# Attention in one transformer block: values held in 32-column strips, turned bands moving, denominators made by ones

### Which function is being tuned?

```python
disp = (x @ W_disp.T).reshape(Bx, Tx, NH, BD).transpose(0, 2, 1, 3)
val = (x @ W_val.T).reshape(Bx, Tx, NH, HS).transpose(0, 2, 1, 3)
...
strain = disp_win - disp[:, :, :, None, :]
fused = strain @ strain_fused_w.T + strain_fused_b
...
bond_logits = (gelu(bond_feats + pos_feat) @ bond_out_w.T)[..., 0]
damage = jax.nn.sigmoid((gelu(damage_feats) @ damage_out_w.T)[..., 0] + damage_out_b)
logits = bond_logits - damage * 10.0
logits = jnp.where(cmask, logits, -jnp.inf)
weights = jax.nn.softmax(logits, axis=-1)
out = jnp.einsum('bhtw,bhtwd->bhtd', weights, val_win)
out = out.transpose(0, 2, 1, 3).reshape(Bx, Tx, Cx)
return out @ c_proj_w.T
...
x = _layernorm(x + attention(x))
x = _layernorm(x + ffn(x))      # ffn: ternary weights, 256 -> 1024 -> 256, GELU
```

### Which lines change?

The weighing is turned round: 32 columns of the values (two heads) are stationary in one 32-column strip for each of four heads, and the turned band moves, 64 tokens at a time. The result has channels on partitions, tokens along the row. The denominators come from 32 columns of ones as stationary operand with the same moving band, in the same layout. So a group of four heads takes 8 products of 64 columns and 4 of 128, where it took 8 of 17 columns. VectorE takes the reciprocal of the denominators and multiplies, in two parts of two groups each; the transposes of the result and their copy are gone. Since each 32-row strip holds a wanted head and another one, the projection runs over four groups, each with a copy of the projection weights in which the other head's 16 rows are zero; VectorE makes the two copies once, at step 13. The results of the last block lie in two PSUM banks, one for each part. Many entries of the step tables are different.

```diff
-TANH_AT = (3, 6)
-COMBINE_AT = (4, 5)
-MASK_AT = (4, 6)
-
-EARLY_MAX_AT = 0
-MAX_AT = (5, 6, 6, 6)
-SUB_AT = (5, 6, 5, 7)
-EXP_AT = (7, 9, 8, 9)
-BAND_AT = ((11, 11, 11), (13, 13, 12), (14, 14, 13), (15, 15, 15))
-COPY_AT = ((13, 13, 11), (14, 14, 14), (15, 15, 14), (16, 16, 16))
-WEIGH_AT = ((14, 14, 14), (16, 15, 15), (17, 17, 16), (17, 17, 16))
+TANH_AT = (3, 11)
+COMBINE_AT = (4, 4)
+MASK_AT = (4, -2)
+
+EARLY_MAX_AT = 4
+MAX_AT = (5, 7, 6, 8)
+SUB_AT = (5, 6, 6, 1)
+EXP_AT = (7, 9, 8, 11)
+BAND_AT = ((11, 11, 13), (13, 13, 15), (14, 14, 15), (15, 15, 16))
+COPY_AT = ((13, 13, 14), (14, 14, 14), (15, 15, 14), (17, 16, 19))
+WEIGH_AT = ((13, 14, 15), (16, 15, 16), (16, 17, 18), (18, 17, 18))
 LAST_BAND_AT = (20, 21, 21, 21)
-LAST_COPY_AT = (17, 19, 21, 20)
-LAST_WEIGH_AT = (21, 21, 21, 22)
-ATTN_AT = (18, 18, 20, 28)
-TURN_ATTN_AT = (19, 18, 17, 25)
-ATTN_OUT_AT = (18, 19, 21, 28)
-RESIDUAL_AT = (19, 18, 17, 5)
-PROJECT_AT = (19, 19, 18, 28)
-STATS_AT = (21, 20, 26, 32)
-NORM_AT = (22, 21, 27, 34)
-TOKENS_AT = (24, 20, 23, 31)
-TOKENS_OUT_AT = (23, 22, 29, 37)
-HIDDEN_BIAS_AT = ((24, 23, 24, 24), (26, 23, 27, 24))
-HIDDEN_AT = ((25, 23, 28, 34), (26, 23, 28, 37), (26, 23, 28, 38), (26, 25, 30, 38))
-GELU_AT = ((26, 24, 25, 34), (27, 26, 26, 38))
-FEED_BIAS_AT = (26, 24, 30, 27)
-FEED_AT = ((26, 25, 34, 38), (26, 27, 35, 39))
-FEED_STATS_AT = (27, 27, 41, 39)
+LAST_COPY_AT = (23, 22, 24, 25)
+LAST_WEIGH_AT = (21, 21, 21, 21)
+ATTN_AT = ((16, 16, 18, 25), (18, 18, 21, 27))
+HALVES_AT = 13
+RESIDUAL_AT = (19, 18, 19, 24)
+PROJECT_AT = (20, 18, 19, 25)
+STATS_AT = (21, 20, 24, 29)
+NORM_AT = (22, 21, 29, 35)
+TOKENS_AT = (24, 23, 23, 30)
+TOKENS_OUT_AT = (23, 23, 33, 37)
+HIDDEN_BIAS_AT = ((24, 23, 25, 25), (24, 24, 31, 27))
+HIDDEN_AT = ((25, 24, 31, 31), (25, 24, 31, 31), (25, 24, 31, 36), (26, 24, 34, 37))
+GELU_AT = ((25, 24, 27, 37), (27, 27, 29, 38))
+FEED_BIAS_AT = (26, 25, 34, 25)
+FEED_AT = ((26, 25, 36, 37), (26, 27, 37, 38))
+FEED_STATS_AT = (27, 26, 39, 38)
 RESULT_AT = (30, 29, 45, 40)
 LAST = 40
 GELU_SET_AT = 14
-FILL_AT = {28: 5}
-DISP_AT = {1: 1, 2: 6, 3: 10}
-FEAT_AT = {0: 2, 1: 2, 2: 10, 3: 13}
+FILL_AT = {28: 1}
...
-        def weigh_bank(b):
-
-            return lt_ps if b == TB - 1 else sum_ps
+        def weigh_bank(b, part):
+
+            bank = (lt_ps, lg_ps[1])[part] if b == TB - 1 else sum_ps
+            return bank[:].rearrange("p (y n t) -> p y n t", y=2, t=P)
 
         def disp_bank(b):
             return turn_ps if b == 0 else sum_ps
 
-        def attention_bank(b):
-            return lg_ps[0][:] if b == TB - 1 else turn_ps[:]
-
         def project_bank(b):
-            return lg_ps[1][:] if b == TB - 1 else sum_ps[:]
+            return lg_ps[0][:] if b == TB - 1 else sum_ps[:]
 
...
-            def attention_out(b):
-                o = weigh_bank(b)[:, 0:NH * VW].rearrange("p (h d) -> p h d", d=VW)
-                dve.wait_ge(pv_done, HG * (b + 1))
-                nc.vector.reciprocal(rden[:], o[:, :, HS]).then_inc(den_done, 1)
-                dve.wait_ge(den_done, b + 1)
-                wait(dve, ot_full, b)
-                nc.vector.tensor_tensor(o_sb[:].rearrange("p (h d) -> p h d", d=HS), o[:, :, 0:HS],
-                                        rden[:].unsqueeze(2).to_broadcast([P, NH, HS]), ALU.mult).then_inc(o_norm, 1)
-
-            def attention_turned(b):
-                dve.wait_ge(ot_full, b + 1)
+            def attention_out(b, part):
+
+                heads = slice(2 * part, 2 * part + 2)
+                dve.wait_ge(pv_done, HG * b + 2 * part + 2)
                 wait(dve, cp_full, b)
-                nc.vector.tensor_copy(oT_sb[:].rearrange("p c t -> p (c t)"), attention_bank(b)[:, 0:C]).then_inc(ot_evac, 1)
+                weighted, total = weigh_bank(b, part)[:, 0, :, :], weigh_bank(b, part)[:, 1, :, :]
+                nc.vector.reciprocal(oT_sb[:, heads, :], total).then_inc(den_done, 1)
+                dve.wait_ge(den_done, 2 * b + part + 1)
+                nc.vector.tensor_tensor(oT_sb[:, heads, :], weighted, oT_sb[:, heads, :], ALU.mult).then_inc(o_norm, 1)
+
+            def projection_halves():
+
+                dve.wait_ge(ident_made, 1)
+                for a in range(2):
+                    nc.vector.tensor_reduce(half_rows[:, a:a + 1], ident[:].rearrange("p (j d) -> p j d", d=QUAD)[:, :, HS * a:HS * (a + 1)],
+                                            mybir.AxisListType.XY, ALU.add).then_inc(halves_made, 1)
+                dve.wait_ge(halves_made, 2)
+                dve.wait_ge(vp_in, 16)
+                dve.wait_ge(disp_evac, TB)
+                nc.vector.tensor_scalar(wd[:], cp, half_rows[:, 1:2], None, ALU.mult).then_inc(halves_made, 1)
+                dve.wait_ge(halves_made, 3)
+                nc.vector.tensor_scalar(cp, cp, half_rows[:, 0:1], None, ALU.mult).then_inc(halves_made, 1)
 
...
+                if step == HALVES_AT:
+                    projection_halves()
+                for part in range(2):
+                    if (b := due(step, ATTN_AT[part])) is not None:
+                        attention_out(b, part)
...
             def weigh_group(b, n, turned):
+
+                weighted, total = weigh_bank(b, n // 2)[:, 0, n % 2, :], weigh_bank(b, n // 2)[:, 1, n % 2, :]
+                for half in range(2):
+                    tokens = slice(W * half, W * (half + 1))
+                    for h in range(HPG):
+                        col = HS * (head_of(n, h) - n // 2)
+                        nc.tensor.matmul(weighted[QUAD * h:QUAD * (h + 1), tokens], V1[:, 2 * b + half, col:col + QUAD],
+                                         turned[:, h, tokens], start=True, stop=True)
                 for h in range(HPG):
-                    for half in range(2):
-                        head = head_of(n, h)
-                        col = head * VW
-                        ins = nc.tensor.matmul(weigh_bank(b)[W * half:W * (half + 1), col:col + VW],
-                                               turned[:, h, W * half:W * (half + 1)],
-                                               V1[:, 2 * b + half, head, :], start=True, stop=True)
+                    ins = nc.tensor.matmul(total[QUAD * h:QUAD * (h + 1), :], ones[:, 0:QUAD], turned[:, h, :],
+                                           start=True, stop=True)
                 ins.then_inc(pv_done, 1)
 
             def weigh_values(b, n):
                 pe.wait_ge(pt_evac, HG * b + n + 1)
                 if n == 0:
                     values_ready(b)
+                if n % 2 == 0:
                     pe.wait_ge(*sum_read[-1])
-                    sum_read.append((o_norm, b + 1))
+                    sum_read.append((o_norm, 2 * b + n // 2 + 1))
                 weigh_group(b, n, pt_sb[:, n % 2, :, :])
 
-            def turn_attention(b):
-                pe.wait_ge(o_norm, b + 1)
+            def project_residual(b):
                 if b == TB - 1:
                     pe.wait_ge(pt_act, HG // 2)
-                else:
-                    pe.wait_ge(*turn_read[-1])
-                    turn_read.append((ot_evac, b + 1))
-                for c in range(CC):
-                    ins = nc.tensor.transpose(attention_bank(b)[:, c * P:(c + 1) * P], o_sb[:, c * P:(c + 1) * P], ident[:])
-                ins.then_inc(ot_full, 1)
-
-            def project_residual(b):
-                if b == TB - 1:
-                    pe.wait_ge(lt_full, ALL // GRP)
                 else:
                     pe.wait_ge(*sum_read[-1])
                     sum_read.append((norm_done, 2 * b + 1))
@@ -1028,9 +1023,12 @@
                                      start=(c == 0), stop=False)
 
             def project_attention(b):
-                pe.wait_ge(ot_evac, b + 1)
-                for c in range(CC):
-                    ins = nc.tensor.matmul(project_bank(b)[:, 0:C], oT_sb[:, c, :], cp[:, c, :], start=False, stop=(c == CC - 1))
+                pe.wait_ge(halves_made, 4)
+                for n in range(HG):
+                    if n % 2 == 0:
+                        pe.wait_ge(o_norm, 2 * b + n // 2 + 1)
+                    ins = nc.tensor.matmul(project_bank(b)[:, 0:C], oT_sb[:, n, :], (cp, wd)[n // 2][:, n % 2, :], start=False,
+                                           stop=(n == HG - 1))
                 ins.then_inc(cp_full, 1)
 
...
```

More of the change, by code:

```diff
@@ L30 @@
 BAND = 2 * W
-VW = HS + 1
 PARTS = 2
@@ L78 @@
 GELU_SET_AT = 14
-FILL_AT = {28: 5}
-DISP_AT = {1: 1, 2: 6, 3: 10}
-FEAT_AT = {0: 2, 1: 2, 2: 10, 3: 13}
+FILL_AT = {28: 1}
+DISP_AT = {1: 0, 2: 8, 3: 10}
+FEAT_AT = {0: 0, 1: 1, 2: 10, 3: 13}
 FEAT_PARTS = ((1, 2), (2, 4))
-VALUES_AT = (16, 17, 20, 23)
-ABS_AT = (0, 1, 3, 5)
+VALUES_AT = (16, 19, 21, 23)
+ABS_AT = (0, 3, 4, 5)
 TOTAL_AT = 5
-TERN_AT = (10, 14, 15, 17, 20, 22, 26, 28, 30, 32, 33, 38)
+TERN_AT = (10, 15, 16, 19, 20, 22, 24, 28, 29, 32, 33, 42)
 DVE_HEADS = 9
@@ L134, in post_ln_block @@
         pt_sb = sb("pt_sb", P, 2, HPG, P)
[L135 to L138, removed]
```

(19 more changed lines are left out.)

### What did one profiled run look like?

The page is one execution under the profiler, slowest core; times in us unless marked ns, Lnnn a source line. Parts: engine busy times, 40 slices in busy tenths (PEclk is TensorE's granted clock), DMA queues, the critical chain, the costliest instruction groups (busy, mean ns, idle before and its releaser), DMA issues.

```text
span 208.9 us, 3653 instructions; the slowest of 8 cores (203.5 to 208.9 us)
## 1 busy us (share of the span) xinstructions
PE 163.7 (78%) x1310; PEld 91.4 (44%) x1310; DVE 147.4 (71%) x219; ACT 150.2 (72%) x120; POOL 146.1 (70%) x105
## 2 busy tenths in 40 slices
PE   7839696895963488869699979869994985998791
PEld 6715253331311033424149525415561443996691
DVE  3489779789999969998994499999601487006302
ACT  2159999979498999979999979897999504112020
POOL 6769999998989999996599699987990104001101
PEclk9975969579999589996969999987998899799999
DMA  5899559003999570000004600000335001270000
GB/s 127 234 295 355 155 117 174 5 17 103 189 199 189 137 219 8 5 0 3 0 2 99 214 0 28 5 2 0 89 67 151 25 3 37 64 201 3 25 0 25
DMA packets 15778, 18.66 MB, mean 89 GB/s; under 512 B 1456, under 2 KB 13968, under 8 KB 15760
## 3 DMA queue, kind: packets, MB, share of 16 engines
q1 hardware_dynamic: 15440, 18.12, 34.5%
q10 hardware_dynamic: 320, 0.31, 0.5%
HBM read 12.42 MB, written 5.51 MB: 86 GB/s over the span
## 4 chain that ended last, share of the span: by engine, by line
PE 36%; DVE 25%; issue 16%; ACT 8%; DMA 7%; POOL 4%; SPq 1%; DVEq 1%; POOLq 0%; ACTq 0%
PE lg_ps L941 14%; DVE ring L668 13%; ACT ring L453 4%; DVE lt_ps L660 3%; DMA band<-band_scratch 3%; PE now_ps L890 3%; PE sum_ps L1089 3%; PE sum_ps L873 2%; DMA wd<-dispT 2%; POOL E_ L611 2%; DMA band_scratch<-E_ 2%; PE sum_ps L996 2%; DVE now_ps L690 2%; POOL ring L600 2%; PE turn_ps L903 1%
## 5 line engine op out<-in xcount | busy, mean ns | idle before, releaser
L600 POOL TENSOR_TENSOR ring<-past,now 128x896 f32<-128x896 f32 (+7 forms) x64 | 125.2, 1999 | 2.7 <-ACT now L466 2.7
L453 ACT ACTIVATE ring<-ring,posb 128x2048 f32<-128x2048 f32 (+7 forms) x64 | 117.1, 1892 | 1.6 <-POOL ring L600 1.6
L668 DVE TENSOR_TENSOR ring<-past,now_ps 128x1152 f32<-128x1152 f32 (+7 forms) x64 | 80.5, 1277 | 6.2 <-PE now_ps L890 3.5
L941 PE MATMUL lg_ps<-ring,small 128*32 128x512 f32 (+14 forms) x512 | 70.6, 657 | 12.4 <-ACT ring L453 12.4
L615 POOL TENSOR_TENSOR rstd<-ve,minus_half 128x1 f32<-128x1 f32 x8 | 4.4, 553 | 38.8 <-DVE ve L774 38.8
L941 PEld LDWEIGHTS lg_ps<-ring,small 128*32 128x32 f32 x512 | 13.1, 118 | 41.1 <-ACT ring L453 19.0
L471 ACT ACTIVATE th<-lt_ps,half_bias 128x256 f32<-128x256 f32 x16 | 7.5, 468 | 15.9 <-DVE lt_ps L660 15.9
L611 POOL TENSOR_TENSOR E_<-logit,mx 128x1024 f32<-128x1024 f32 (+1 forms) x4 | 8.3, 2087 | 14.4 <-DVE mx L729 10.6
L660 DVE STREAM_TRANSPOSE lt_ps<-lg_ps 128x512 f32<-128x512 f32 x16 | 11.6, 725 | 0.3 <-PE lg_ps L941 0.3
L1089 PE MATMUL sum_ps<-w,hT 128*128 128x256 f32 x48 | 11.4, 384 | 0.1
L745 DVE COPY pt_sb<-now_ps 128x512 f32<-128x512 f32 x3 | 2.0, 683 | 11.6 <-PE now_ps L964 9.2
(11 more groups left out here) (154 smaller groups left out, 216.7 us busy)
## 6 DMA issues: line engine op xcount, KB each, us to landing
band<-band_scratch SPq DMA_DIRECT2D x8, 512.0 KB, 5.8
band_scratch<-E_ SPq DMA_DIRECT2D x4, 512.0 KB, 11.4
past<-features SPq DMA_DIRECT2D x4, 512.0 KB, 11.8
band_scratch<-E_ SPq DMA_DIRECT2D x32, 64.0 KB, 2.6
w<-w1T SPq DMA_DIRECT2D x1, 1024.0 KB, 8.3
w<-w2T SPq DMA_DIRECT2D x1, 1024.0 KB, 12.2
past<-features SPq DMA_DIRECT2D x4, 256.0 KB, 5.6
now<-features SPq DMA_DIRECT2D x4, 224.0 KB, 12.0
```

Source lines behind the costliest of these rows:

```text
L453: nc.scalar.activation(v, v, ACT.Gelu, bias=posb[:, u:u + 1]).then_inc(gelu_done, 1)
L600: nc.gpsimd.tensor_tensor(to, before, at, ALU.subtract).then_inc(diff_pool, 1)
L668: nc.vector.tensor_tensor(to, before, at, ALU.subtract).then_inc(diff_dve, 1)
L941: ins = nc.tensor.matmul(lg_ps[r % 2][32 * hg:32 * hg + 32, :].rearrange("p (h t) -> p h t", h=HPG)[:, :, lo:P], wlog[:, s, :], ring[:, g ...
```

### What were the times without the change?

| | value |
|---|---|
| time before, median of 2 runs | 209.33 us (208.55 to 210.12) |
| profiled execution, own time | 210.59 us |
| its span on the slowest core (cores: 203.5 to 208.9) | 208.9 us |
| VectorE (DVE) busy | 147.4 us, 71% |
| ScalarE (ACT) busy | 150.2 us, 72% |
| GpSimd (POOL) busy | 146.1 us, 70% |
| TensorE (PE) busy | 163.7 us, 78% |
| mean granted TensorE clock of that core | 0.900 |

### Did it help?

Slower: a run takes 12.0% more time than it did.

The changed kernel took 235.37 us (median of 11 runs, 232.43 to 238.12) beside 210.27 us for the kernel before (median of 10 runs, 207.57 to 212.83). The ratio is 1.1198, with a 95% interval of 1.1122 to 1.1275: 25 us slower. Ratios and their intervals use only executions in the faster of two states, so they need not equal the quotient of the medians. The profiled execution took 232.25 us itself; its spans were 225.0 to 230.5 us.

A forecast was written before the change was run, and what follows sets the result against it. Bound by the stages where VectorE and ScalarE build the logits, then a serial attention tail. Attention terms +2.0, +0.3, +1.5 and +1.5, less 1 us for placing, gave 209.3 + 4.3, about 213.5 us; range 208.2 to 217.5.

The forecast's parts named there:

- the whole attention: Attention of all four blocks: +2.0 us for block 0, +0.3 for block 1, +1.5 for block 2, +1.5 for the last.
- the new placing: Changed step tables: new placing of the operations may win back 1 us.
- VectorE in the full stage: Stretch 80 to 110 us: VectorE busy 29.10 of 30 us, added work paid nearly in full; +2.0 us for block 0.
- The length of one reciprocal: VectorE's division: 4 to 7 ns for each element, so 1.2 to 1.9 us for a reciprocal of 256.
- The stage of block 1: Attention of block 1: the change adds only 0.3 us.
- The tail: Serial stretch after the last unit, every attention step on the chain: +1.5 us for block 2, +1.5 for the last block.
- the last block's own chain: Last block, weighing to projection: 2.00 + 0.27 + 0.43 + 0.45 + 0.44 us becomes about 5.2, +1.5 with gaps saved.
- The added TensorE work: Weighing of four groups, 2.00 us before: the ones products add an estimated 0.5 us.

### Why was the prediction right in its direction and wrong in its size?

**The main cause.** The kernel became 25 us slower, and the largest share is the reciprocal of all 32,768 denominators of a part, 256 for each partition, eight times, where there had been 16 for each partition, four times. Eight reciprocals exceed eight copies of the same size by 8 x 1.31 = 10.5 us of VectorE. With the preparation of the weight copies left out, the kernel took 228.75 us with the reciprocals and 214.47 us with copies of the same size in their place: 14.3 us. Where the parts below say "with the reciprocals" and "with copies", they mean these two kernels. Walked from the kernel before, one part at a time, the ratios are:

| kernel | ratio | this part |
|---|---|---|
| before | 1 | |
| before, new step tables | 1.0174 | 1.7%, 3.6 us |
| and the turned weighing, with neither reciprocals nor preparation | 1.0240 | 0.7%, 1.4 us (the intervals overlap) |
| and the reciprocals | 1.0918 | 6.8%, 14.3 us |
| and the preparation: the changed kernel | 1.1198 | 2.8%, 5.9 us |

The shares hold for this order of taking them: with the preparation left in, copies for reciprocals gave back 12.4 us (235.37 to 222.94), and leaving out the preparation as well then gave back 8.5.

**The steps of the forecast that failed.** It put the whole attention at 2.0 + 0.3 + 1.5 + 1.5 = 5.3 us, and by the walk above it cost 14.3 + 1.4 = 15.7, of which the 1.4 lie within the noise; it credited the new placing with 1 us, and that cost 3.6; and it had no term for the preparation, which cost 5.9.

**The direction, and VectorE in the full stage: right, and the term too small.** The forecast was 213.5 us, slower, since VectorE was full and would pay for the reciprocals. For block 0 it counted 2.0 us, although its own figures, 3.8 us of VectorE where there had been 1.1, give 2.7, and it had called such work paid nearly in full. The second softmax was 2.5 us later by the reciprocals alone, measured against copies on the slowest core of each kernel; two reciprocals exceed two copies by 2.6.

**The length of one reciprocal: right.** From the reciprocal of 16 elements, 0.22 us, the forecast read 4 to 7 ns for each element, and 1.2 to 1.9 us for 256. It took 1.72 to 1.77 us; with 0.16 us fixed, that is 6.2 ns for each element, where a copy pays 1. The sum had used 1.5, 0.2 too little, or 1.9 us for all eight. The Trainium skill, in "VectorE: DVE Perf Modes" under the hardware budget of the pipeline, says that Reciprocal is an iterated division with a repeat count of 8. The trace agrees in that an element costs several times what it costs in a copy; eight of the page's 0.96 GHz cycles for each of 256 elements would be an estimate of 2.1 us, and the trace has 1.73.

**The stage of block 1: a slack that was there, but too small.** The forecast counted 0.3 us for it and gave no reason. On four of the eight cores the reciprocals made this stage 1.0 us longer, 41.2 us where it took 40.2 with copies: of their 2.6 us, 1.6 went into waits of 0.82 and 0.88 us that VectorE had right behind the divisions. The larger idle piece of the stage, 5.2 us in which VectorE waits for the feed-forward of the block before, ends 12 us ahead of the first division and absorbed nothing. On the four other cores the stage took 42.6 to 45.2 us. On the slowest of the profiled execution it took 42.6, and the 1.4 us more are TensorE's clock, which was in no term: residual and projection of block 1 took 1.22 + 2.84 us there and 0.71 + 1.89 on a core at full clock. With copies six of the eight cores also had this projection at a lower clock, up to 3.4 us, and all eight took 40.2 us; with the reciprocals the slack that hid it was gone.

**The tail: the largest miss in the reciprocals' share.** The forecast gave each of the two blocks of the tail 1.5 us, and on the slowest cores the reciprocals alone cost 4.5 us each. For the last block's own chain the forecast was close: from the first product of the weighing to the end of the second multiplication it expected 5.2 us, and this took 5.4. What it missed lies ahead of that.

- Between the last two softmaxes, the two divisions of block 2 stand on VectorE in front of the maximum of the last block: 2.6 us more on seven of eight cores. On the slowest core 1.8 us came on top; there the second half of the feed-forward of block 1 took 3.40 us at a lower clock, and 1.99 on the seven others. Why the clock fell on that core is open.
- From the last softmax to the weighing of block 3 passed 18.5 us, with copies 16.2. With copies the chain went through HBM with the last weights. With the reciprocals it went over TensorE, through residual, projection and feed-forward of block 2 at half clock: 1.22 + 3.43 = 4.65 us for the first two, where a core at full clock took 0.71 + 1.89 = 2.6. All eight cores with reciprocals had this (17.6 to 18.5 us); with copies two of the eight had the projection at half clock, and they took 17.1 us where the six others took 15.1 to 16.7.
- From the weighing of block 3 to the end of its projection the two divisions cost 2.3 us more.

In the ten microseconds that hold residual and projection of block 2, TensorE was granted 0.50 of its clock with the reciprocals and 0.83 with copies; the levels are 1.2 and 2.4 GHz, and 0.83 is a mix of both. Before the fall TensorE waited 2.12 us for the first division of block 2, and it was busy 1.88 of the 4 us from 174 to 178 us. "TensorE: Matmul & The Clock Gate" in the Trainium skill says, in its part on the clock gate, that the throttled state is the default and activity releases it; the trace agrees in that the low clock follows these waits.

**The preparation of the weight copies: in no term.** The forecast did not name it. It costs 5.9 us. Its two products read and write SBUF while GpSimd subtracts in SBUF, and they took 1.7 and 2.2 us on all eight cores of the changed kernel's profile; the first exponentials were 4 us later for it, at 68.2 to 69.6 us where they began at 63.8 to 65.4 without. In the changed kernel with copies for reciprocals the first product took 8.8 to 9.2 us on four of the eight cores, and with five filler products of TensorE in the tail instead of one 8.3 and 9.2 us on two, until a run of four subtractions had ended, and these cores were later still, at 71.6 to 74.3 us. The slowest core was one of them both times: with copies for reciprocals their spans were 216.0 to 221.1 us beside 209.9 to 215.8 for the others, with five fillers 228.8 and 231.0 beside 223.4 to 227.2. With the products reading PSUM at the same place they took 0.62 us each on every core, and the kernel took 229.33 us. The Trainium skill's "GPSIMD Engine Reference", Specifications, says that GpSimd shares its SBUF interfaces with VectorE, with contention for VectorE instructions in a two-port mode or with two SBUF inputs. The trace agrees in that these products are long beside a busy GpSimd; alone one took 0.49 us, less than the 0.69 of a copy out of PSUM, which would fit a two-port mode, but no run shows the mode. In the profiled execution of the changed kernel no core had the long form. That the longer of its other runs had it is likely, and not shown.

**The new placing: wrong in sign.** It was credited with 1 us. The kernel before with the new tables took 212.46 us, ratio 1.0174: they cost 3.6 us by the ratio, the single filler product of TensorE in the tail, where there had been five, among them.

**The added TensorE work: over-estimated.** The forecast gave the four groups of the weighing 0.5 us more than their 2.00 us. They took 0.44 us each, and 1.9 us in all in the kernel with copies and no preparation, although each group has 4 products more. Products in four 32-column strips run beside one another, as their times show: eight records of 128 columns took 0.22 us, 0.03 each, where sixteen such records of the feed-forward, each over the full width, took 1.79 us, 0.11 each.

The range ended at 217.5 us. With the attention at its measured 15.7 us and all else as forecast the sum would be 209.3 + 15.7 - 1 = 224.0 us, so the range would have been missed by that alone; the preparation and the tables make up the rest.

### What carries over to other kernels?

Before a small reciprocal, or any operation whose cost per element is not that of a copy, is spread over a whole tile, multiply it out and ask what waits for it: here 1.3 us more than a copy became 1.8 us for each reciprocal, because the work that waits for it used up the slack of other engines and ran in part at TensorE's half clock. Price one-time preparation like anything else: look at what the other engines do in SBUF at that moment, and read all cores, since one delayed core of eight sets the time. Idle time of an engine in a stage is slack only where it lies behind the new work: here 1.7 us of short waits behind the divisions took up 1.6 us, and a piece of 5.2 us ahead of them none.

### What did the runs show of the hardware that was not expected?

- A product of 512 float32 elements for each partition from SBUF to SBUF took 0.49 us with GpSimd idle, 1.7 to 2.2 us beside GpSimd's subtractions, and up to 9.22 us, until a run of four of them ended. The two forms occur in the same execution on different cores. A product of 384 elements out of PSUM took 0.62 us beside a busy GpSimd on all eight cores.
- Which form the first product took went with its start. On all 18 cores with the short form, over three executions, it began 0.70 to 0.73 us after the run of four subtractions had begun; on the six with the long form it began between 0.72 us before and 0.26 us after. Why is open.
- Sixteen and eight records of the turned weighing (8 products of 64 columns and 4 of 128, in four strips of 32 columns) took 0.22 us each at full clock and 0.43 us at half clock.
